# Theta parts on GpSimd, far keys' rows on VectorE and ScalarE, and other places for g's turns, the shifts and the first splits, in a two-layer attention kernel

**Profile.** The page is one execution under the profiler, slowest core; times in us unless marked ns, Lnnn a source line. Parts: engine busy times, 40 slices in busy tenths (PEclk is TensorE's granted clock), DMA queues, the critical chain, the costliest instruction groups (busy, mean ns, idle before and its releaser), DMA issues.

```text
span 179.5 us, 2952 instructions; the slowest of 8 cores (178.3 to 179.5 us)
## 1 busy us (share of the span) xinstructions
PE 169.2 (94%) x1096; PEld 144.4 (80%) x1096; DVE 131.5 (73%) x223; ACT 108.1 (60%) x189; POOL 31.1 (17%) x63
## 2 busy tenths in 40 slices
PE   6789999999999989999999998996989999899992
PEld 2689999999999989999884656783568787688992
DVE  1177857746976699779537789998897999767563
ACT  5166555245916694295448396788998976545210
POOL 2000000000000000000020155000545633653400
PEclk9969999999999999999999999999999999999999
DMA  6899999999999999500583011000000001111013
GB/s 131 226 345 322 277 342 345 311 320 274 320 318 331 299 329 284 199 4 0 135 211 121 4 29 38 0 0 2 5 0 2 0 0 62 58 58 58 37 70 131
DMA packets 11807, 26.91 MB, mean 150 GB/s; under 512 B 1488, under 2 KB 3216, under 8 KB 11792
## 3 DMA queue, kind: packets, MB, share of 16 engines
q1 hardware_dynamic: 11792, 26.72, 47.5%
HBM read 24.32 MB, written 2.10 MB: 147 GB/s over the span
## 4 chain that ended last, share of the span: by engine, by line
PE 66%; DVE 22%; DMA 4%; ACT 4%; issue 2%; SPq 0%; DVEq 0%; ACTq 0%
PE psum L702 11%; PE psum L703 8%; PE psum L704 8%; DVE nmax L1305 7%; PE psum L682 5%; PE psum L683 5%; PE psum L684 5%; DVE pT L1322 5%; PE psum L705 4%; DMA in_ring<-in_xT 4%; PE psum L963 3%; PE psum L734 2%; DVE graw L1292 2%; PE psum L812 2%; PE psum L739 2%
## 5 line engine op out<-in xcount | busy, mean ns | idle before, releaser
L702 PE MATMUL psum<-xT 128*128 128x258 f32 x128 | 44.6, 349 | 2.4 <-DVE xT L1164 1.8
L1167 DVE TENSOR_TENSOR xT<-in_ring,xT 128x1024 fp32r<-128x1024 f32 x29 | 35.2, 1222 | 12.3 <-ACT xT L513 12.3
L703 PE MATMUL psum<-xT 128*128 128x258 f32 x128 | 37.1, 290 | 0.0
L704 PE MATMUL psum<-xT 128*128 128x258 f32 x128 | 37.0, 289 | 0.0
L513 ACT CAST xT<-in_ring 128x1024 fp32r<-128x1024 f32 x29 | 30.2, 1052 | 8.1 <-DMA in_ring<-in_xT 8.1
L705 PE MATMUL psum<-xT 128*128 128x130 f32 x128 | 29.3, 229 | 0.0
L702 PEld LDWEIGHTS psum<-xT 128*128 128x128 f32 x128 | 25.2, 197 | 4.3 <-DVE xT L1164 2.0
L452 POOL TENSOR_SCALAR pT<-expT 128x1024 fp32r<-128x1024 f32 x16 | 21.8, 1362 | 37.9 <-ACT expT L620 37.9
L703 PEld LDWEIGHTS psum<-xT 128*128 128x128 f32 x128 | 25.5, 199 | 0.1
L704 PEld LDWEIGHTS psum<-xT 128*128 128x128 f32 x128 | 25.1, 196 | 0.0
L705 PEld LDWEIGHTS psum<-xT 128*128 128x128 f32 x128 | 25.0, 195 | 0.0
(11 more groups left out here) (190 smaller groups left out, 310.7 us busy)
## 6 DMA issues: line engine op xcount, KB each, us to landing
in_ring<-in_xT SPq DMA_DIRECT2D x29, 512.0 KB, 13.2
x_own<-in_x SPq DMA_DIRECT2D x8, 256.0 KB, 13.8
xl<-in_x SPq DMA_DIRECT2D x8, 256.0 KB, 13.0
x_plain<-in_x SPq DMA_DIRECT2D x8, 256.0 KB, 6.5
in_ring<-in_xT SPq DMA_DIRECT2D x6, 256.0 KB, 6.8
out_y<-x_own SPq DMA_DIRECT2D x6, 256.0 KB, 2.5
out_y<-x_own SPq DMA_DIRECT2D x4, 128.0 KB, 2.0
wgtT<-in_wgtT SPq DMA_DIRECT2D x1, 256.0 KB, 12.4
```

The lines of the kernel that those rows point to most:

```text
L702: nc.tensor.matmul(gram_bank(b, GRAM_C)[:, 0:SYMW], own[:, 0:P], own[:, 0:SYMW], start=first, stop=last)
L703: nc.tensor.matmul(gram_bank(b, GRAM_A)[:, 0:SYMW], low[:, 0:P], own[:, 0:SYMW], start=first, stop=False)
L704: nc.tensor.matmul(gram_bank(b, GRAM_B)[:, 0:SYMW], low[:, P:2 * P], own[:, 0:SYMW], start=first, stop=last)
L1167: tt(xT_lo(n), xt_in[:, n % XRING], xT_hi(n), ALU.subtract).then_inc(tr_lo, 1)
```

**Starting point.**

| | before |
|---|---|
| median of 3 runs | 181.55 us |
| fastest run | 180.94 us |
| the profiled execution | 181.38 us, span 179.5 us on the slowest core |
| TensorE busy | 169.2 us (94%) |
| VectorE busy | 131.5 us (73%) |
| ScalarE busy | 108.1 us (60%) |
| GpSimd busy | 31.1 us (17%) |
| chain that ended last | TensorE 66%, VectorE 22%, DMA 4%, ScalarE 4% |

**Task.**

```python
def layer0(x):                      # x: (4, 256, 4096), no softmax
    theta = theta_w @ x + theta_b   # 128 channels each
    phi   = phi_w @ x + phi_b
    g     = g_w @ x + g_b
    f     = theta.T @ phi / 4096
    y     = (f @ g.T).T
    wy    = w_w @ y + w_b
    wy    = gamma * (wy - mean(wy)) / sqrt(var(wy) + 1e-5) + beta   # over images and positions
    return wy + x

def layer1(x):
    theta = theta_w @ x + theta_b            # 32 channels, 4096 queries
    phi   = maxpool2(phi_w @ x + phi_b)      # 32 channels, 1024 keys
    g     = maxpool2(g_w @ x + g_b)          # 128 channels, 1024 values
    out   = g @ softmax(theta.T @ phi).T
    return gamma * (out_w @ out + out_b) + x
```

**Change tried.**

- The splits of tiles 0, 1 and 2 stand after chunks 16, 18 and 22 in place of 19, 21 and 23. Their loads are issued where they were.
- Theta of tile 0 is split as before. For tiles 1 to 3 ScalarE copies theta with its bias out of PSUM into `theta_plain`, and GpSimd makes both parts from it.
- The far keys' low parts go straight into their rows of `phi4` by VectorE, and all four second rows are written by ScalarE; two copies by DMA and four by GpSimd leave.
- The bias of g leaves g and goes, through the output weights, into the output bias; TensorE turns the pooled g directly, one place sooner.
- The shifts are written in the final type at once, turned by a product with `ident_r`, and stand in a slot of the first energies' PSUM; the first energies and row maxima around them change places.

```diff
-X_SPLITS = {19: (0,), 21: (1,), 23: (2,), 27: (3,), 29: (4,), 30: (5,), 31: (6, 7)}
+X_SPLITS = {16: (0,), 18: (1,), 22: (2,), 27: (3,), 29: (4,), 30: (5,), 31: (6, 7)}
...
-    return TL * m + TL + 1 - AHEAD
+    return TL * m + TL + 1 - AHEAD + (m == NT - 1)
...
-            return psum[:, B_STEP] if m == 0 else psum[:, B_STEP + 1]
+            return psum[:, B_STEP] if m == 0 else slot(TL * m + TL - 1)[:, 0]
...
+        def turned_at(i):
+
+            return {3: (0,), 5: (1, 2)}.get(i, (PROJECTIONS[i - 1][1],) if i > 5 else ())
...
+                if m == 0:
+                    sp.wait_ge(th_hi, 1)
+                else:
+                    sp.wait_ge(late_theta_hi, m)
...
-            copy_theta(0)
-            copy_theta(1)
-            sp.wait_ge(keys_hi, 1)
-            for rows, part in FAR[:FAR_BY_DMA]:
-                sp.dma_start(phi4[D:2 * D, part].bitcast(F32), key_h[rows].bitcast(F32)).then_inc(keys_second, 16)
-            copy_theta(2)
-            copy_theta(3)
+            for m in range(NT):
+                copy_theta(m)
...
-                pool.wait_ge(keys_lo, 1)
-                for j, (rows, part) in enumerate(FAR):
-                    nc.gpsimd.tensor_scalar(phi4[2 * D:3 * D, part], key_l[rows], 1.0, 1.0, ALU.mult, ALU.mult).then_inc(keys_moved, 1)
-                    pool.wait_ge(keys_moved, len(FAR) + j + 1)
+
+            def late_theta(p):
+
+                rows, pair = theta_rows(p), p // 2
+                pool.wait_ge(theta_out_plain, pair + 1)
+                nc.gpsimd.tensor_scalar(theta4[hi_rows(p), p], theta_plain[rows, pair], 1.0, 1.0, ALU.mult, ALU.mult).then_inc(late_theta_hi, 1)
+                pool.wait_ge(late_theta_hi, p)
+                nc.gpsimd.tensor_tensor(theta4[D:2 * D, p], theta_plain[rows, pair], theta4[hi_rows(p), p], ALU.subtract).then_inc(late_theta_lo, 1)
+                pool.wait_ge(late_theta_lo, p)
...
             far_keys_out()
+            for p in range(1, NT):
+                late_theta(p)
...
+                if n == LATE_SPLITS:
+                    nc.scalar.copy(ident_r[:], ident[:]).then_inc(ident_set, 1)
...
-                for rows, part in FAR[FAR_BY_DMA:]:
+
+            def far_keys_second_rows():
+                for rows, part in FAR:
                     nc.scalar.activation(phi4[D:2 * D, part], keyp[rows], ACT.Identity, bias=key_bias[rows]).then_inc(keys_two, 1)
...
-                if p == 0:
-                    act.wait_ge(bias_ev, 1)
-                rows = theta_rows(p)
-                nc.scalar.activation(theta4[hi_rows(p), p], psum[rows, tp_bank(p // 2)], ACT.Identity,
-                                     bias=sm[rows, S_BT:S_BT + 1]).then_inc(th_hi, 1)
+            def first_theta_hi():
+
+                act.wait_ge(phi_pool, 1)
+                act.wait_ge(bias_ev, 1)
+                rows = theta_rows(0)
+                nc.scalar.activation(theta4[hi_rows(0), 0], psum[rows, tp_bank(0)], ACT.Identity, bias=sm[rows, S_BT:S_BT + 1]).then_inc(th_hi, 1)
+
+            def theta_out_of_bank(pair):
+
+                act.wait_ge(phi_pool, pair + 1)
+                rows = slice(2 * D, 3 * D) if pair == 0 else slice(0, 3 * D)
+                nc.scalar.activation(theta_plain[rows, pair], psum[rows, tp_bank(pair)], ACT.Identity,
+                                     bias=sm[rows, S_BT:S_BT + 1]).then_inc(theta_out_plain, 1)
...
-            def bias_g(p):
-                act.wait_ge(g_raw, p + 1)
-                if p == 0:
-                    act.wait_ge(bias_ev, 2)
-                if p >= GPRING:
-
-                    act.wait_ge(gt_mm, p - GPRING + 1)
-                nc.scalar.activation(gpool[:, p % GPRING], graw[:, p % 2], ACT.Identity, bias=smc(S_BG)).then_inc(g_bias, 1)
+            def output_bias_out():
+
+                act.wait_ge(out_bias_mm, 1)
+                act.wait_ge(out_bias_part, 1)
+                for m in range(KT):
+                    ins = nc.scalar.activation(smc(S_FB + m), psum[:, 3, OUT_BIAS_AT + m:OUT_BIAS_AT + m + 1], ACT.Identity, bias=smc(S_GB + m))
+                ins.then_inc(out_bias_ev, 1)
...
                     exponent1(e)
                 if (kind, p) == ("tp", 0):
                     scaled_w()
-                    theta_hi(0)
+                    first_theta_hi()
                     phi_high(0)
                     phi_second_rows(0)
-                    theta_hi(1)
                 elif (kind, p) == ("tp", 1):
+                    phi_high(1)
                     weight_g_hi()
-                    phi_high(1)
-                    theta_hi(2)
+                    theta_out_of_bank(0)
                     phi_second_rows(1)
                     far_keys_high()
                 else:
                     if (kind, p) == WEIGHT_X_STEP:
                         weight_x_hi()
-                        theta_hi(3)
-                    bias_g(p)
-                if g_at(i - 2) is not None:
-                    turned_g_hi(g_at(i - 2))
+                        far_keys_second_rows()
+                        theta_out_of_bank(1)
+                        output_bias_out()
+                for turned in turned_at(i):
+                    turned_g_hi(turned)
             shift_row(0)
-            turned_g_hi(NC - 2)
             turned_g_hi(NC - 1)
             for e in range(EARLY - 1, AHEAD - 1):
                 exponent1(e)
@@ -671,10 +691,12 @@
                     attn_hi_last()
                 if s < NS:
                     exponent2(s)
-                if s + AHEAD - 1 < NE:
-                    exponent1(s + AHEAD - 1)
                 if shift_of(s) is not None:
                     shift_row(shift_of(s))
+                if s + AHEAD < NE:
+                    exponent1(s + AHEAD - 1)
+                if s + AHEAD == NE + 1:
+                    exponent1(NE - 1)
...
-                pe.wait_ge(g_bias, p + 1)
-                nc.tensor.transpose(psum[:, g_bank(p), 0:P], gpool[:, p % GPRING], ident[:]).then_inc(gt_mm, 1)
+                pe.wait_ge(g_raw, p + 1)
+                nc.tensor.transpose(psum[:, g_bank(p), 0:P], graw[:, p % GPRING], ident[:]).then_inc(gt_mm, 1)
+
+            def output_bias_product():
+
+                pe.wait_ge(bias_ev, 2)
+                pe.wait_ge(w_sum, 2)
+                for m in range(KT):
+                    ins = nc.tensor.matmul(psum[:, 3, OUT_BIAS_AT + m:OUT_BIAS_AT + m + 1], gwo[:, m * P:(m + 1) * P], smc(S_BG), start=True, stop=True)
+                ins.then_inc(out_bias_mm, 1)
...
-                    pe.wait_ge(keys_second, 16 * FAR_BY_DMA)
-                    pe.wait_ge(keys_two, len(FAR) - FAR_BY_DMA)
-                    pe.wait_ge(keys_moved, 2 * len(FAR))
+                    pe.wait_ge(keys_two, len(FAR))
+                    pe.wait_ge(keys_moved, len(FAR))
+                    pe.wait_ge(keys_lo, len(FAR))
                     pe.wait_ge(wx_lo, 1)
-                    pe.wait_ge(bias_ev, 2)
+                if e == 1:
+                    pe.wait_ge(out_bias_ev, 1)
                 if e >= SLOTS:
 
                     pe.wait_ge(ex1, e - SLOTS + 1)
+                if shift_of(e - AHEAD) is not None:
+
+                    pe.wait_ge(sh_row, shift_of(e - AHEAD) + 1)
...
-                    pe.wait_ge(ex2, 2 * (shift_step(m) + 1))
+                    pe.wait_ge(ex1, TL * m + TL)
                 for r in range(TL):
-                    ins = nc.tensor.transpose(shift_bank(m)[0:2, r * P:(r + 1) * P], shift2[:, r], ident[:])
+                    ins = nc.tensor.matmul(shift_bank(m)[0:2, r * P:(r + 1) * P], shift2[:, r], ident_r[:], start=True, stop=True)
...
-                    if jj == 1 and s >= 1 and shift_of(s - 1) is not None:
-
-                        pe.wait_ge(sh_row, shift_of(s - 1) + 1)
...
+                    if jj == 0 and s + LAG == LAG + 1:
+                        energies1(LAG + AHEAD)
...
-                        pe.wait_ge(th_lo, 2 * b + 2)
+                        pe.wait_ge(theta_out_plain, b + 1)
+                        if b == 0:
+                            pe.wait_ge(th_lo, 1)
...
-                if g_at(i - 2) is not None:
-                    turn_g(g_at(i - 2))
+                    output_bias_product()
+                for turned in turned_at(i):
+                    turn_g(turned)
+                for e in blocks_at(i):
+                    energies1(e)
                 if (kind, p) == PROJECTIONS[-1]:
                     turn_shift(0)
-                for e in blocks_at(i):
-                    energies1(e)
-            turn_g(NC - 2)
             turn_g(NC - 1)
...
-                if s + AHEAD < NE and s <= LAG:
+                if s < LAG:
                     energies1(s + AHEAD)
                 if s == NS - 2:
                     for h, m in ((0, 0), (0, 1), (1, 0)):
                         x1_last(h, m)
                 if LAG <= s < NS + LAG:
                     attend(s - LAG)
-                if s + AHEAD < NE and s > LAG:
+                if shift_of(s) is not None:
```

(61 more changed lines are left out.)

**Effect.** The edit cost 4.2% of the run time.

The change made the kernel slower: 188.75 us (median) against 181.56 us, a ratio of 1.0418 with a 95% interval of 1.0373 to 1.0464. The profiled execution took 188.82 us, with a span of 187.0 us on the slowest core, core 0. In some executions of these kernels the cores of one die run slower (one of four of the kernel before took 199.84 us), and the ratios leave these out.

A forecast was written before the change was run, and what follows sets the result against it. TensorE was taken as the bound, without idle time in the Gram stage and busy 9.47 of 10 us in the projections. Sum: 181.55 + 5.5 + 0.5 - 1.7 = 185.9 us, 8 times in 10 between 180.5 and 189.5.

The forecast's parts named there:

- The wait: Gram stage: ScalarE waits 4.5 to 5 us for tile 0's load, so TensorE stands about 4 us ahead of chunk 17.
- What follows the wait: Gram stage after chunk 17: 1.5 us for VectorE's remaining work, and a lower clock that could add about 1 us.
- 1.5 us for VectorE's order of work: Gram stage: VectorE still owes sums and image's results, tile 1's split stands ahead of chunk 19; estimated loss 1.5 us.
- 0.5 us for the clock: After TensorE's idle time: a lower clock could add about 1 us; the sum has + 0.5.
- 6.0 forecast: Gram stage with moved splits: loss 5.5 us, nothing later giving it back, and 0.5 us in the sum.
- The projections: After the statistics: VectorE freed of about 1.2 us, ScalarE of 3.2 us; TensorE nearly full, so 1 us gain counted.
- the shorter turns of g and the shifts: Turns of g and shifts become shorter: a gain of 0.7 us.
- The loop: Later orders of the energies were claimed to about cancel; no gain or loss counted.
- -1.7 us for all but the splits: Projections' gain of 1 us and 0.7 us for shorter turns of g and shifts; energies' later orders about cancel.

**Why the prediction was right in its cause and wrong in two of its terms.**

The kernel became 4.2% slower (188.75 us; 185.9 had been predicted, within 180.5 to 189.5). The main cause is that the split of tile 0 was moved ahead of the landing of its load, so that TensorE stood 4.72 us and then ran at half clock. With the one line that moves the splits of tiles 0 to 2 as the only change, the kernel before took 3.55% more (3.14 to 3.96%); with that line alone put back, the changed kernel took only 0.88% more than the kernel before (0.59 to 1.16%).

- **The wait: right.** The prediction read that tile 0's load, issued at 32.4 us, needs 12 to 14 us to land, while ScalarE now reaches the split at 42 us; it forecast chunk 17 ready at 50.3 us and TensorE idle for about 4 us. In the trace ScalarE's cast starts at 47.80 us after 5.76 us of waiting for that load, and TensorE starts chunk 17 at 51.30 us after 4.72 us. With the loads of tiles 0 to 2 issued sooner and the splits at the new places, TensorE stood ahead of chunk 17 on no core, and two executions took 184.42 and 184.56 us, within the range of the kernel with the old splits (183.25 to 184.61 us): the place costs little, the load's landing decides it.
- **What follows the wait: mis-sized.** The prediction added 1.5 us for VectorE's order of work and 0.5 us for the clock. The first, an estimate without a row behind it, did not appear: on core 0 the trace shows no second wait of TensorE for VectorE in the rest of the Gram stage. It came out, as 0.7 us, only in the kernel that issues the loads sooner. The clock took far more: the granted clock was 0.50 from 52 to 56 us, so the products from chunk 17 to chunk 18 took 5.07 us in place of 2.71, a cost of 2.36 us. The Trainium skill, TensorE: Matmul & The Clock Gate, section What's actually happening, says that "the default state is throttled, and activity releases the throttle"; the trace agrees, with 0.50 (1.2 GHz) after 4.72 us of idle time and 1.00 (2.4 GHz) before and later. Together the loss was 7.1 us on the slowest core, against 6.0 forecast; that the two are near is partly luck, as the term that did not come made up for most of the clock. The longest wait did not make the slowest core: core 3 stood 5.6 us, and its span was 185.9 us; core 0, whose clock was 0.50 from 52 to 56 us where core 3 had 0.59, took 187.0.
- **The projections: about right.** They were to gain 1 us and, with the shorter turns of g and the shifts, 1.7 us. From the statistics' product to the loop's first energies they took 30.1 us before and 28.7 us with the change and the old splits, a gain of 1.4 us. With the old splits and the loop's old order, the kernel was 0.5% faster than before (0.2 to 0.8%).
- **The loop: wrong.** The step that failed said that the later orders of the first energies "about cancel". The energies of block 9 came later, and VectorE, in program order, stood 1.53 us for them with the low part of the probabilities behind; TensorE then stood 1.62 us for that low part. With the old splits the loop took 52.3 us in place of 50.3, and 53.6 us on the three cores where the clock fell behind this wait. When only that row maximum was put behind the low part, the loop took 50.8 us, and the kernel without the moved splits went from 0.9% slower to 0.6% faster than before. The prediction gave no price to what stands behind the maximum on its engine.

So the forecast of -1.7 us for all but the splits came out as +1.6 us, 3.3 us off, and the splits alone, 6.0 us in the forecast, measured 6.5 us. These make up the distance of 2.85 us from 185.9 to 188.75 within the noise. The effects of the two parts measured alone, 3.55% and 0.88%, add up to 4.4%, within the interval of the whole change (3.7 to 4.6%). What the early issue of the three loads costs the chunks' own loads is left open: the kernel that issues them sooner also has the loop's loss, and the two were not run apart.

**What to carry to other kernels.**

Before moving work that needs a load to an earlier place, compare the place's time with the time at which that load lands: among the chunks' loads of 512 KB each, the two loads of one tile (256 KB each) needed up to 15 us here, and an engine that waits in order hands the whole wait on to everything that feeds the bottleneck. When an operation moves later, look at what stands behind its consumer on that engine: one row maximum ahead of a ready subtraction cost 1.5 us, and swapping the two gave it back. When TensorE is going to stand, look at the clock behind the wait too: on the slowest core here 4.7 us of waiting brought 2.4 us of half clock with it.

**What the runs showed of the hardware beyond what was expected.**

- The same wait of 1.6 us in the loop was followed by a clock of 1.00 from 134 to 142 us on five cores and of 0.79 on three, in one execution of one program; the loop then took 52.2 to 52.3 us or 53.6 us. So the time of such an execution depends on whether any core's clock falls.
- VectorE's subtraction of two SBUF tiles (128 x 1024) took 2.03 us when a copy of GpSimd had started 0.09 us ahead of it, and 1.23 us in the corrected order, where it started as GpSimd's copy ended. The Trainium skill, SBUF — State Buffer, section Who interferes with whom, says that a VectorE instruction with two SBUF inputs contends with a GpSimd instruction that reads SBUF; the two rows agree with it, as 2.03 us is about the rest of GpSimd's copy (0.95 us) and then most of a subtraction.
